# A two-layer graph network on one core: prologue and V stage shared out anew over four engines, and each unit's products ordered by mask

## The edit

It moves work of the prologue among the engines: five of VectorE's eight copies of Wh and the square of W go to ScalarE, one centring goes from VectorE to GpSimd, two of four squares go from ScalarE to GpSimd, and three loads are issued behind them. The first row of s is broadcast by TensorE from s0 itself, with no diagonals from GpSimd. Warm-up transposes are put ahead of TensorE's first matmuls. In the V stage both slopes lie side by side in one buffer: VectorE makes one product, GpSimd the other, ScalarE one 1024-wide high copy, and VectorE one low part for both. Of the first 14 units ScalarE makes all four signs in the odd ones, and VectorE one (two in unit 0) in the even ones, as before. There are five sign buffers for three and 14 ring slots for 15. In each unit the AND mask's products stand ahead of the XOR mask's, with a wait of its own for each; the steps behind the first strip come one to two units later.

```diff
-SLOTS = 15
+SLOTS = 14
 LAG = US + 12
 HELD = NU - 3 * US
-SPARE = 7
...
+V_UNITS = 14
+WH_ON_DVE = (0, 4, 8)
...
+WARM = 50
+WARM2 = 16
+STEPS0 = {3: 2, 5: 3, 7: 5, 8: 6, 9: 7}
...
-GB = 3
+GB = 5
...
+
+        def dve_signs(u):
+
+            return u >= V_UNITS or u % 2 == 0
+
+        def signs_made(u):
+
+            return sum(dve_signs(i) for i in range(u + 1))
...
+            def squared(g):
+
+                bl = slice(16 * g, 16 * g + 16)
+                pool.wait_ge(sem("i_xc_pool"), g)
+                pool.tensor_tensor(sq[:, bl, :], xs[:, bl, :], xs[:, bl, :], ALU.mult).then_inc(sem("i_sq_pool"), 1)
...
             centred(1)
+            centred(2)
             pool.wait_ge(sem("x_landed2"), 16)
             pool.wait_ge(sem("x_landed3"), 16)
             load(0)
             centred(3)
-            for n in range(1, B):
-                load(n)
-
-
-            pool.wait_ge(sem("i_s"), 1)
-            for b in range(B):
-                pool.tensor_scalar(diag[:, b], identf[:], s0[:, b:b + 1], 1.0, ALU.mult,
-                                   ALU.mult).then_inc(sem("i_diag"), 1)
-
...
-            v_product(0)
             for c in range(NV):
-                if c + 1 < NV:
-                    v_product(c + 1)
-                v_low(c)
-                if c == 7:
-                    pool.wait_ge(sem("i_ps_hT"), 8)
...
-            pool.wait_ge(sem("i_ps_Wh"), 16)
+                v_part(c)
+                if 2 <= c < 7:
+                    n = c + 2
...
+                    load(n)
...
+            def v_low(c):
+
+                lo, hi = V_CHUNKS[c]
+                need("v_hi", c + 1)
+                need("v_t", c + 1)
+                need("v_t2", c + 1)
+                dve.scalar_tensor_tensor(out=Vn[:, lo:hi, :, DX:DX + D], in0=Vn[:, lo:hi, :, 0:D], scalar=-LOW,
+                                         in1=vt[c % 2][:, 0:hi - lo], op0=ALU.mult,
+                                         op1=ALU.add).then_inc(sem("v_lo"), 1)
+
...
             v_part(0)
+            below(0)
             dve.tensor_scalar(te, e12, VMAX * LOW, None, ALU.mult).then_inc(sem("v_te"), 1)
-            below(0)
-            v_part(1)
+            masks(0)
             v_low(0)
             need("v_te")
             need("v_den_hi")
             dve.scalar_tensor_tensor(out=Vk[:, :, :, DX + D], in0=Vk[:, :, :, D], scalar=-LOW, in1=te, op0=ALU.mult,
                                      op1=ALU.add).then_inc(sem("v_den_lo"), 1)
-            masks(0)
+            need("i_ps_sT")
+            dve.tensor_copy(sT, psA[0:D, 3, 0:P]).then_inc(sem("i_sT"), 1)
+            v_part(1)
             below(1)
             v_low(1)
...
+                if u // 2 + 2 < NV:
+                    (v_low if u % 2 else v_part)(u // 2 + 2)
                 if u == 1:
                     row_factors()
-                if u >= US:
+                if US <= u < 2 * US:
+                    post(0, STEPS0.get(u - US, -1) if u > US + 2 else -1)
...
             def wh_out(g):
+                if g in WH_ON_DVE:
+                    return
                 need("i_ps_Wh", g + 1)
                 act.activation(Wh[:, 4 * g:4 * g + 4, :].rearrange("p b n -> p (b n)"),
-                               psA[:, 1, 0:4 * (D + 2)], ACT.Copy).then_inc(sem("i_Wh_odd"), 1)
+                               psA[:, g % 2, 0:4 * (D + 2)], ACT.Copy).then_inc(sem("i_Wh_act"), 1)
...
+            need("w_landed", 48)
+            act.activation(Wsq, Wx[0:D, 0:D], ACT.Square).then_inc(sem("i_Wsq"), 1)
+            need("i_xc_dve")
+            act.activation(sq[:, 0:16, :], xs[:, 0:16, :], ACT.Square).then_inc(sem("i_sq_act"), 1)
             for g in range(8):
 
                 need("i_ps_hT", g + 1)
                 act.activation(hT[:, 4 * g:4 * g + 4, :].rearrange("p b n -> p (b n)"), h_bank(g),
                                ACT.Relu).then_inc(sem("i_hT"), 1)
                 if g:
+                    wh_out(2 * g - 2)
                     wh_out(2 * g - 1)
-                if 1 <= g < 5:
-                    q, bl = g - 1, slice(16 * (g - 1), 16 * (g - 1) + 16)
-                    need(("i_xc_dve", "i_xc_pool")[q % 2], q // 2 + 1)
-                    act.activation(sq[:, bl, :], xs[:, bl, :], ACT.Square).then_inc(sem("i_sq"), 1)
+                if g == 1:
+                    need("i_xc_pool", 1)
+                    act.activation(sq[:, 16:32, :], xs[:, 16:32, :], ACT.Square).then_inc(sem("i_sq_act"), 1)
+            wh_out(14)
             wh_out(15)
             need("i_neg_T", 2)
             need("i_t")
             act.activation(e2, tcol[:], ACT.Exp, bias=neg_T2, scale=SLOPE).then_inc(sem("i_e"), 1)
             act.activation(e1, tcol[:], ACT.Exp, bias=neg_T).then_inc(sem("i_e"), 1)
...
+            def v_high(c):
+
+                lo, hi = V_CHUNKS[c]
+                need("v_t", c + 1)
+                need("v_t2", c + 1)
+                act.activation(Vn[:, lo:hi, :, 0:D], vt[c % 2][:, 0:hi - lo], ACT.Copy, scale=1 / LOW).then_inc(sem("v_hi"), 1)
+
             need("s_first")
 
             def below(u):
 
                 after(act, m2_ready, u - GB + 1)
                 for q in range(PAIRS):
-                    for l in range(2 - q // (PAIRS - 1) if u else 2 - 2 * q):
...
+                if US + 2 <= u < 2 * US + 2:
+                    post(0, STEPS0.get(u - 2 - US, -1) if u > US + 4 else -1)
+                elif u >= US + 2:
                     post((u - 2) // US - 1, (u - 2) % US)
+                below(u)
                 if u < 2:
                     v_high(u)
-                below(u)
-                if u % 2 == 1 and u // 2 + 2 < NV:
-                    v_high(u // 2 + 2)
-                if u == 2:
+                if u == 0:
+                    need("i_e", 2)
+                    act.activation(Vk[:, :, :, D], e12, ACT.Copy, scale=VMAX).then_inc(sem("v_den_hi"), 1)
+                if u >= 3 and u % 2 == 1 and u // 2 + 1 < NV:
+                    v_high(u // 2 + 1)
...
+            for _ in range(WARM):
+                pe.transpose(pT[1][:, 0:P], ident[:], ident[:])
             need("w_landed", 48)
             pe.transpose(psA[0:D, 0, 0:D], Wx[0:D, 0:D], identf[0:D, 0:D]).then_inc(sem("i_ps_WT"), 1)
+            for _ in range(WARM2):
+                pe.transpose(pT[1][:, 0:P], ident[:], ident[:])
             need("i_WT", 2)
             pe.matmul(psA[:, 1, 0:2], WT2, a12, start=True, stop=True).then_inc(sem("i_ps_Wa"), 1)
...
+            def s_first(b):
+
+                return pe.matmul(psA[:, 2, P * b:P * b + P], s0[:, b:b + 1].broadcast_to([P, P]), identf[:],
+                                 start=True, stop=True, skip_group_check=True)
+
             need("i_s")
-            need("i_UT", 2)
-            pe.transpose(psL[0:D, 0, 0:P], s0, identf[:]).then_inc(sem("i_ps_sT"), 1)
             need("i_tm")
             need("i_g", 1)
             pe.transpose(psL[0:1, 1, 0:P], tm, identf[:]).then_inc(sem("i_ps_tm"), 1)
+            s_first(0)
+            s_first(1)
             need("i_stT")
             pe.matmul(psL[:, 1, 0:1], ones[0:1, :], stT, start=True, stop=True).then_inc(sem("i_ps_T"), 1)
-            need("i_diag", B)
-            for b in range(B):
-                last = pe.matmul(psA[:, 2, P * b:P * b + P], ones, diag[:, b], start=True, stop=True,
-                                 skip_group_check=True)
-            last.then_inc(sem("i_ps_s"), 1)
+            s_first(2)
+            s_first(3).then_inc(sem("i_ps_s"), 1)
+            pe.transpose(psA[0:D, 3, 0:P], s0, identf[:]).then_inc(sem("i_ps_sT"), 1)
...
@@ -878,23 +902,38 @@
                 if s == 0:
                     if c == 0:
                         need("v_den_lo")
-                    need("v_lo1", chunk_of(c) + 1)
-                    need("v_lo2", chunk_of(c) + 1)
-                pe.wait_ge(m1_ready, u + 1)
-                for b in range(B):
-                    if c == 0:
-                        after(pe, att_ready, 2 * B * (s - 1) + 2 * b + 2)
+                    need("v_lo", chunk_of(c) + 1)
+                if u == 0:
+                    need("s_first")
+                    need("i_sT")
+
+                def products(b, k):
+
+                    mask = M[:, u % 2, k, :].bitcast(F8).rearrange("p (q i l) -> p q i l", q=PAIRS, l=2)
                     for q in range(PAIRS):
                         for l in range(2):
                             tile = 2 * PAIRS * c + 2 * q + l
-                            for k in range(2):
-                                mask = M[:, u % 2, k, :].bitcast(F8).rearrange("p (q i l) -> p q i l", q=PAIRS, l=2)
-                                last = pe.matmul(psA[:, b, VW * k:VW * k + VW], mask[:, q, b * P:b * P + P, l],
-                                                 V[:, tile, VP * k:VP * k + VW],
-                                                 start=(c == 0 and q == 0 and l == 0 and k == 0),
```

(205 more changed lines are left out.)

3 lines of the change are left out of this document (2 added, 1 removed).

## The computation

```python
h = jnp.maximum(_layernorm(x, axis=-1), 0.0)
# L0
Wh = h @ W
e = (Wh @ a1)[:, None] + (Wh @ a2)[None, :]
e = jax.nn.leaky_relu(e, negative_slope=0.2)
scores = jnp.where(adj > 0, e, NEG_INF)
x = x + jax.nn.elu(jax.nn.softmax(scores, axis=1) @ Wh)
h = jnp.maximum(_layernorm(x, axis=-1), 0.0)
# L1: deg = a.sum(axis=0)
agg = jnp.einsum('ji,jd->id', a, h)
x = x + jax.nn.relu(agg @ U.T / deg[:, None])
```

## Baseline

| what | before |
|---|---|
| time, median of 3 runs (lowest to highest) | 893.04 us (890.87 to 893.22) |
| the profiled execution: its time, its span | 891.13 us, 889.2 us |
| busy: TensorE, VectorE, ScalarE, GpSimd | 860.0, 697.9, 560.5, 303.4 us |
| TensorE matmuls begun in 40 to 50, 50 to 60, 60 to 70 us | 129, 99, 173 |
| granted TensorE clock in 30 to 40, 40 to 50, 50 to 60 us (share of full) | 0.50, 0.86, 0.83 |
| `Wh` copies in the prologue: on VectorE, on ScalarE | 8 of 430 ns, 8 of 396 ns |
| centring of a quarter of x (128x1024): VectorE, GpSimd | 1225 ns, 1896 ns |
| square of W on VectorE; a square of a quarter of x on ScalarE | 0.21 us; 1072 ns |
| high copy of a V piece on ScalarE, 512 wide | 0.61 us |
| the eight `hT` evictions on ScalarE: start of the first, start of the last | 10.20, 23.07 us |
| TensorE's pitch of a unit with `sums` around 400 us | 3.16 us |
| DMA share of 16 engines, 30 to 150 us | 1.04 to 1.07 |
| issue of the first five adjacency loads | 11.35, 15.98 (two), 24.34, 40.51 us |

### Profiler output for the unedited kernel

The page is one execution under the profiler, slowest core; times in us unless marked ns, Lnnn a source line. Parts: engine busy times, 40 slices in busy tenths (PEclk is TensorE's granted clock), DMA queues, the critical chain, the costliest instruction groups (busy, mean ns, idle before and its releaser), DMA issues.

```text
span 889.2 us, 33437 instructions
## 1 busy us (share of the span) xinstructions
PE 860.0 (97%) x14676; PEld 852.1 (96%) x14676; DVE 697.9 (78%) x1247; ACT 560.5 (63%) x996; POOL 303.4 (34%) x595
## 2 busy tenths in 40 slices
PE   5889999999999999999999999999999999999997
PEld 4789999999999999999999999999999999999996
DVE  6879778778787878778787877778787877877676
ACT  4478886767576666767576666757666676676101
POOL 3543433233342314233241323333231423332423
PEclk9699999999999999999999999999999999999999
DMA  7999999998888896988889797988889698820133
GB/s 139 117 126 108 121 113 121 113 111 94 85 102 92 99 105 87 101 85 102 86 106 100 87 105 92 95 86 102 89 103 106 72 104 86 91 29 8 44 73 84
DMA packets 53746, 83.77 MB, mean 94 GB/s; under 512 B 10656, under 2 KB 18912, under 8 KB 53600
## 3 DMA queue, kind: packets, MB, share of 16 engines
q0 software_dynamic: 33792, 67.11, 76.8%
q1 hardware_dynamic: 18608, 13.47, 5.4%
q10 hardware_dynamic: 1200, 1.05, 0.4%
HBM read 278.73 MB, written 4.23 MB: 318 GB/s over the span
## 4 chain that ended last, share of the span: by engine, by line
PE 85%; DVE 5%; ACT 4%; issue 1%; POOL 1%; POOLq 0%; DVEq 0%; ACTq 0%
PE psA L892 47%; PE psL L914 23%; PE psT L871 11%; PE psA L914 3%; ACT below L737 2%; DVE masks L555 1%; DVE masks L559 1%; DVE below L545 1%; PE psA L955 1%; POOL p L313 1%; ACT att L748 0%; DVE sums L571 0%; PE psT L946 0%; DVE adj_ring L608 0%; ACT V L723 0%
## 5 line engine op out<-in xcount | busy, mean ns | idle before, releaser
L737 ACT ACTIVATE below<-s_rows,t_column 128x512 int8<-128x512 f32 x767 | 483.2, 719 | 62.4 <-DVE masks L555 62.1
L892 PE MATMUL psA<-V,masks 128*128 128x130 f16 x8192 | 509.0, 221 | 7.5 <-DVE masks L559 7.4
L892 PEld LDWEIGHTS psA<-V,masks 128*128 128x128 fp8e4 x8192 | 477.0, 98 | 9.0 <-issue 5.0
L914 PE MATMUL psL<-h,adj_ring 128*128 128x129 f16 x3712 | 248.3, 220 | 0.2 <-DVE sums L571 0.2
L571 DVE TENSOR_TENSOR sums<-sums,psL 128x516 f32<-128x516 f32 x216 | 149.4, 692 | 125.6 <-issue 113.3
L914 PEld LDWEIGHTS psL<-h,adj_ring 128*128 128x128 fp8e4 x3712 | 219.6, 98 | 0.6 <-issue 0.3
L555 DVE TENSOR_TENSOR masks<-psT,below 128x1024 uint16<-128x1024 uint16 x256 | 175.6, 686 | 18.9 <-ACT below L737 8.0
L559 DVE TENSOR_TENSOR masks<-psT,masks 128x1024 uint16<-128x1024 uint16 x256 | 177.1, 692 | 8.9
L871 PE MATMUL psT<-ident,adj_ring 128*128 128x128 bf16 x2048 | 157.2, 220 | 0.0
L545 DVE TENSOR_SCALAR below<-s_rows,neg_t_column 128x512 int8<-128x512 f32 x257 | 136.4, 531 | 0.3 <-ACT s_rows L728 0.3
L871 PEld LDWEIGHTS psT<-ident,adj_ring 128*128 128x128 bf16 x2048 | 126.0, 98 | 0.2
(11 more groups left out here) (132 smaller groups left out, 420.8 us busy)
## 6 DMA issues: line engine op xcount, KB each, us to landing
adj_ring<-adj POOLq DMA_DIRECT2D x64, 1024.0 KB, 13.9
s_rows<-s_dram SPq DMA_DIRECT2D x15, 256.0 KB, 6.1
xb<-x SPq DMA_DIRECT2D x16, 128.0 KB, 2.9
x_dram<-xb SPq DMA_DIRECT2D x16, 128.0 KB, 5.7
out<-adj_ring SPq DMA_DIRECT2D x8, 256.0 KB, 2.6
adj_ring<-x SPq DMA_DIRECT2D x2, 512.0 KB, 5.9
adj_ring<-x ACTq DMA_DIRECT2D x2, 512.0 KB, 6.3
adj_ring<-L_gnn_W SPq DMA_DIRECT2D x2, 16.0 KB, 4.5
```

The source lines that it names most:

```text
L737: last = act.activation(G[:, u % GB, q, :, l], srow[:, u // US % SR, :], ACT.Sign, bias=tcol[:, tile:tile + 1])
L892: last = pe.matmul(psA[:, b, VW * k:VW * k + VW], mask[:, q, b * P:b * P + P, l], V[:, tile, VP * k:VP * k + VW], start=(c == 0 and q == 0 ...
L914: last = pe.matmul(sum_bank(v, i)[:, HW * t:HW * t + HW], ring[:, start:start + P], h2[:, s % 3, b, 0:HW], start=(t == 0 and b == 0), stop ...
```

## Forecast, written ahead of the run

TensorE was taken as busy throughout from the 29th unit, so gains come before it, with ScalarE limiting fourteen V-stage units. From 893.0 us, 5 for the prologue and 6 for the V stage give 882, range 876.5 to 889.

## Timing with the edit

The kernel needs nearly the same time, 0.47% more.

| | before | after |
|---|---|---|
| time, median of 6 runs | 892.62 us (890.87 to 893.34) | 896.14 us (895.96 to 897.02) |
| span of the profiled execution | 889.2 us | 894.2 us |
| `t_column` on VectorE | 28.09 | 25.53 |
| first product (unit 0) | 39.03 | 33.71 |
| products of unit 28 | 119.09 | 124.26 |

The ratio is 1.0047, with a 95% interval of 1.0035 to 1.0058: slower. The table (us from the start of the span) says where. The first product comes 5.3 us earlier, unit 28 comes 5.2 us later, and what follows the first `sums` takes as long as before, within 1.1 us. So the first 28 units take 90.6 us instead of 80.1.

What follows compares the result with a forecast made beforehand.

Steps and rivals of the forecast that it cites:

- The prologue gives about 5 us: Before TensorE's first product: work taken off VectorE and GpSimd's diag products removed, together about 5 us gained.
- The column terms: VectorE's queue in the prologue: 3.6 us of work leaves it, so t_column ends near 24.7 us instead of 28.09.
- the stretch behind them: From t_column to the first product: GpSimd's four diag products and their wait, 1.4 us, go; 1.5 us net gain.
- The V stage (from unit 0 to unit 28), limited by ScalarE, takes 75 us instead of 80: Units 0 to 28: fourteen ScalarE-limited units take 40 us, fourteen more 32, filling and hand-over 3; gain 5 to 6.
- 5.7 for ScalarE: V stage, ScalarE's work for two units: seven signs 4.5 us and one 1024-wide copy about 1.2.
- 3 us in all for the column sums: V stage on TensorE: some 3 us for column sums, besides 63.3 for 28 units at the undisturbed pitch of 2.26.
- the queue does not bind: Before unit 28: DMA engines are full, but TensorE waits for no adjacency load, so the queue was expected to cost nothing.
- The strongest way to no gain: Late loads 1 to 3 and ScalarE keep unit 28 in place, warm-up transposes delay W's chain: 893 to 894 us.
- the long stretch: From the 29th unit to the last sixteen: TensorE busy throughout, one unit every 3.16 us, not shortened by the change.

## Afterwards

### Why the prediction was wrong

The change made the kernel slower by 0.47% (896.14 for 892.62 us), and the main cause is that GpSimd, which now makes one product of V and then issues one load, stood 43.9 us before six loads because the load queue was full: 38.5 of them before the five loads issued while V is made, so that later pieces of V, and TensorE's products with them, came late. With the loads moved behind later products, and nothing else, the kernel took 880.79 us; with the queue's room for load descriptors doubled, and nothing moved, 880.96.

- *The prologue gives about 5 us.* It gave 5.3: the first product starts at 33.71 us instead of 39.03. The parts were sized less well, and their errors cancel, which is luck. The column terms came 2.6 us earlier (25.53 for 28.09), where 3.4 were forecast, and the stretch behind them was shortened by 2.8 us (10.9 to 8.2), where 1.5 were. The forecast had left the clock out of that stretch: TensorE's products that broadcast the first row of s took 2.07 us in the kernel before, with a granted clock of 0.50 from 30 to 40 us, and 0.61 and 0.71 us in the changed one, at 1.00. No run takes the moves of the prologue apart.
- *The V stage (from unit 0 to unit 28), limited by ScalarE, takes 75 us instead of 80.* It took 90.6. With the loads moved behind later products it took 75.3 (33.78 to 109.04 us), and with the room doubled 74.7, so the forecast of 882 us fits a kernel in which the queue does not hold up V. It left out the term that decided. Yet that 75 came out is in part luck, for ScalarE is not the limit there. With the room doubled TensorE was busy all of the time from 40 to 70 us and waited for no other engine, and two units took 5.65 us, its own 2 x 2.26 and 1.13 for a group of column sums; ScalarE's work for two units is 5.45 us (seven signs in 4.39, a copy in 1.06). The kernel before has the same 5.65 us from 57.59 to 74.54 us. The forecast put 5.7 for ScalarE, and only 3 us in all for the column sums, which cost 6.8 (six groups). What the stage gained, 5.4 us with the room doubled, lies mostly in its first four units (14.1 us for 18.6), where TensorE of the kernel before had stood 2.76 us for a mask and then taken 3.36 us for 32 products.
- *The DMA engines are full, but TensorE's waits name no adjacency load, so the queue does not bind.* This is the step that failed. It asked only whether data arrive in time, and they do, in every run. But a full queue has a second way to cost time: it holds the engine that issues. The kernel before already had 8.4 us of such idle time, ahead of one load in the prologue and one just before unit 28, and none while V was made: there GpSimd made the next piece's product before each of its five loads, and two products lay between some of the loads. The changed kernel issues a load behind each product from the third to the seventh, so each product from the fourth to the eighth stands behind a held load. Room came once in about 10 us (loads at 48.43, 59.83, 69.69 and 79.85 us), while the two units that need a product take TensorE some 5 to 6. At the worst of these TensorE waited 4.69 us.
- *What the waits cost.* TensorE waited 12.1 us for the low part, against 2.2 with the loads moved; that is 9.9 of the 15.3 us between the two V stages. About 4.7 more are the lower clock behind the two longest waits: each time the 32 products took 3.65 us for 1.98 and the transposes behind them 1.06 for 0.61, and the unit after that lost 0.1 to 0.3. The Trainium skill, "TensorE: Matmul & The Clock Gate", in its part 1 on the clock gate, says that an idle array falls to half its clock and that activity releases it; the trace agrees, with a mean granted clock of 0.66 in both stretches of 10 us and 1.00 in those beside them.
- *The strongest way to no gain was to be late loads, ScalarE and the warm-up.* None was it. With VectorE's share of the signs as before the kernel took 896.25 us, no better, and TensorE waited for no load. Behind the warm-up transposes W's transpose starts 0.5 us later (7.44 us for 6.96), and the column terms still came 2.6 us earlier. The old sharing of the signs was not tried without the held loads.
- *The product order, five sign buffers and one ring slot less do nothing to the long stretch.* From the first `sums` to the end the span has 767.2 us, 768.3 before. With the old product order the changed kernel took 896.96 us.

The Trainium skill, "DMA: Bandwidth & Descriptors", in its section on SWDGE, HWDGE and iDMA, says that for a DMA issued by GpSimd that engine's own processors write the descriptors into rings kept in a piece of SBUF. That fits the run with twice the room, where the idle time before loads vanished. That a full queue holds the engine is what the traces show.

### What to carry to other kernels

Before work is moved onto an engine that also issues DMAs, look at the idle time ahead of its issues and at how full the DMA engines are: behind a full queue every later instruction of that engine is paced by the transfers, here one load in 10 us. Issue the load later, behind more of such work, or give the queue room; either brought this change from 0.5% slower to 1.2% faster. That the consumer waits for no data proves only that the data come in time, not that the issuing engine is free.

### What the runs showed of the hardware

With the given room the queue took three loads of 1 MB and held GpSimd at the fourth (5.35 us before load 3, which was issued at 26.79); with twice the room loads 1 to 3 went out in a row in 2.28 us, and later ones at 33.89, 36.70, 42.47, 48.59 and 54.25 us, without a wait. The loads issued early brought nothing of their own: both kernels that lost the wait took 881 us.
